# MLP of a pass taken in the next pass instead of two passes later, in a recommendation tower on one core

**Profile.** One profiled execution on the slowest core, in us unless ns is written; L12 is line 12 of the kernel. 1 busy time (PEld: TensorE's weight loads), 2 busy tenths in 40 slices (PEclk: granted clock), 3 DMA queues, 4 the chain that ended last, 5 costly groups with the idle time before them and its releaser, 6 DMA issues.

```text
span 398.0 us, 10609 instructions
## 1 busy us (share of the span) xinstructions
PE 339.4 (85%) x4208; PEld 319.3 (80%) x4208; DVE 237.6 (60%) x174; ACT 154.3 (39%) x254; POOL 259.4 (65%) x269
## 2 busy tenths in 40 slices
PE   0188667598759999999999999999999999988666
PEld 0187557597759998999899989998999899878564
DVE  4299984297625883698359744975487656521111
ACT  1167433134323354434533444354534352233212
POOL 5788887777777777777777777777777776001200
PEclk9999989699989999999999999999999999999969
DMA  4999646455655434764366445564564545001300
GB/s 73 255 256 276 182 94 123 146 122 123 86 177 119 117 82 112 168 123 100 94 172 140 94 86 169 125 113 98 168 129 105 99 144 131 2 2 40 106 8 0
DMA packets 50021, 47.31 MB, mean 119 GB/s; under 512 B 21100, under 2 KB 43908, under 8 KB 49998
## 3 DMA queue, kind: packets, MB, share of 16 engines
q1 hardware_dynamic: 41598, 29.89, 33.2%
q0 software_dynamic: 8384, 17.09, 16.3%
q10 hardware_dynamic: 16, 0.01, 0.0%
HBM read 38.09 MB, written 8.86 MB: 118 GB/s over the span
## 4 chain that ended last, share of the span: by engine, by line
PE 64%; POOL 21%; issue 7%; DMA 3%; ACT 2%; SPq 2%; DVE 0%; ACTq 0%; POOLq 0%
PE ring L692 30%; POOL emb L397 21%; PE zps L704 11%; PE ring L710 6%; PE ring L681 5%; PE ring L711 5%; PE ring L712 5%; PE ring L742 2%; DMA emb<-tbl,idx 1%; DMA bounce<-zb 1%; SPq L239 1%; SPq L247 1%; ACT xt L549 1%; DMA idx<-ids 0%; ACT h L577 0%
## 5 line engine op out<-in xcount | busy, mean ns | idle before, releaser
L397 POOL DMA_INDIRECT emb<-tbl,idx x256 | 254.9, 996 | 79.9 <-issue 76.8
L446 DVE TENSOR_TENSOR onehot<-ids_wide,row_of 128x2048 fp32r<-128x2048 int32 x80 | 179.6, 2282 | 56.9 <-PE ring L692 47.0
L692 PE MATMUL ring<-onehot,table 128*128 128x256 f32 (+1 forms) x1280 | 172.7, 292 | 27.0 <-DVE table L480 18.8
L692 PEld LDWEIGHTS ring<-onehot,table 128*128 128x128 f32 (+1 forms) x1280 | 162.5, 197 | 33.6 <-issue 22.5
L560 ACT COPY xt<-ring 128x256 f32<-128x256 f32 x80 | 54.8, 685 | 106.5 <-PE ring L692 101.6
L704 PEld LDWEIGHTS zps<-xt 128*54 128x54 f32 x2048 | 54.7, 131 | 11.1 <-issue 5.2
L704 PE MATMUL zps<-xt 128*54 128x54 f32 x2048 | 58.5, 216 | 5.1 <-DVE zb L432 2.7
L549 ACT COPY xt<-ring 128x512 f32<-128x512 f32 (+1 forms) x80 | 46.5, 644 | 15.2 <-PE ring L681 14.6
L681 PE MATMUL ring<-ident,emb 128*128 128x128 f32 x272 | 38.7, 281 | 14.6 <-DMA emb<-tbl,idx 13.7
L681 PEld LDWEIGHTS ring<-ident,emb 128*128 128x128 f32 x272 | 30.9, 143 | 17.4 <-issue 13.5
L710 PE MATMUL ring<-zs_hi,w_hi 117*128 117x256 f32 (+2 forms) x128 | 38.0, 296 | 5.1 <-DVE zs_lo L474 5.1
(11 more groups left out here) (38 smaller groups left out, 152.5 us busy)
## 6 DMA issues: line engine op xcount, KB each, us to landing
ids_wide<-ids_rows SPq DMA_DIRECT2D x80, 128.0 KB, 4.2
bounce<-zb SPq DMA_DIRECT2D x32, 182.2 KB
emb<-tbl,idx POOLq DMA_INDIRECT x256
zb<-tbl SPq DMA_DIRECT2D x7, 448.0 KB
bounce<-zb SPq DMA_DIRECT2D x30, 87.8 KB
zs<-bounce SPq DMA_DIRECT2D x77, 27.0 KB
zs<-tbl SPq DMA_DIRECT2D x3, 448.0 KB
emb<-dense SPq DMA_DIRECT2D x16, 64.0 KB
```

The costliest lines, as they stand in the source:

```text
L397: pool.indirect_dma_start(emb[:, k, x, :], None, tables[f], bass.IndirectOffsetOnAxis(ap=idx[:, k, f:f + 1].bitcast(U32), axis=0),).then_i ...
L446: nc.vector.tensor_tensor(onehot[:, t % BUFS, :, :], ids_wide[:, t % SLOTS, :].unsqueeze(1).to_broadcast([P, TC, NS]), row_of[:].unsqueeze ...
L692: last = nc.tensor.matmul(ps[:, 0:NS], table[0:kk, t, h, c, :], onehot[0:kk, t % BUFS, c, :], start=(c == 0 and h == 0), stop=(c == TC - 1 ...
```

**Timings so far.**

- time, median of 3 (range): 400.19 us (399.26 to 400.98)
- the profiled execution's own time; its span: 399.88 us; 398.0 us
- TensorE busy: 339.4 us (85%)
- GpSimd busy: 259.4 us (65%)
- VectorE busy: 237.6 us (60%)
- ScalarE busy: 154.3 us (39%)
- mean granted TensorE clock, share of full speed: 0.973

**Reference program.**

```python
T = jnp.concatenate([dense[:, None, :], embs], axis=1)     # 2048 x 27 x 128
Z = jnp.einsum('bnd,bmd->bnm', T, T)
z = Z[:, iu0, iu1]                                         # 351 pairs
h = jnp.concatenate([z, r_dense], axis=1)                  # 2048 x 479
h = jnp.maximum(h @ W_top1 + b_top1, 0.0)                  # 512
h = jnp.maximum(h @ W_top2 + b_top2, 0.0)                  # 256
y = h @ W_top3
```

**Change tried.**

`LAG` becomes 1: pass `i` runs the MLP of pass `i - 1`. The split of `zs` moves from the end of the products of tile 0 to after lookup 7. In passes two to seven both halves of layer 1 come after the lookups, and the turns of tile 1 come after layer 2. In the last pass all products come first, then the MLP of the pass before; the MLP of the last pass follows. The second buffer for the last `zs` is gone.

```diff
-LAG = 2
+LAG = 1
+    SPLIT_AFTER = 7
-        "second": OPEN + LOOKS[2:] + TURN1,
-        "steady": OPEN + LOOKS[2:BUFS] + LAST[0:1] + LOOKS[BUFS:] + TURN1 + LAST[1:],
-        "last": OPEN + LOOKS[2:BUFS] + LAST[0:1] + LOOKS[BUFS:] + LAST[1:] + TURN1,
+        "steady": OPEN + LOOKS[2:] + LAST[:3] + TURN1 + LAST[3:],
+        "last": OPEN + LOOKS[2:] + TURN1 + LAST,
...
 # VectorE, one_pass
-                    if mlp and t == BUFS + 1:
-                        split_h1(i, 0)
...
-                if not last:
-                    make_onehot(i + 1, 0)
-                    make_onehot(i + 1, 1)
-                take_z(dve, nc.vector.tensor_copy, 0, i, 0, 0)
-                if not last:
-                    make_onehot(i + 1, 2)
-                if mlp:
-                    split_h1(i, 1)
-                take_z(dve, nc.vector.tensor_copy, 0, i, 0, 2)
                 if not i_is(i, 0):
                     split_zs(i)
                 if not last:
-                    place_dense(i)
+                    make_onehot(i + 1, 0)
+                if mlp and not last:
+                    split_h1(i, 0)
+                take_z(dve, nc.vector.tensor_copy, 0, i, 0, 0)
+                if not last:
+                    make_onehot(i + 1, 1)
+                if mlp and not last:
+                    split_h1(i, 1)
+                take_z(dve, nc.vector.tensor_copy, 0, i, 0, 2)
+                if not last:
+                    make_onehot(i + 1, 2)
                 take_z(dve, nc.vector.tensor_copy, 0, i, 1, 0)
+                place_dense(i)
                 take_z(dve, nc.vector.tensor_copy, 0, i, 1, 2)
...
 # ScalarE, one_pass
-                    if mlp and t == BUFS - 1:
-                        take_l1(i, 0)
+                    if not i_is(i, 0) and t == SPLIT_AFTER:
+                        split_zs(i)
+                early = mlp and not last
+                if early:
+                    take_l1(i, 0)
...
 # TensorE, one_pass
-                    if mlp and t == BUFS - 1:
-                        layer(i, ("l1", 0))
-                if not last:
+                early = mlp and not last
+                if early:
+                    layer(i, ("l1", 0))
+                if i_is(i, 0):
                     for g in range(RING):
                         turn(i, 1, g)
 
                 pe.wait_ge(ring_taken, fill_number(i, ("look", NT - 1)) + 1)
                 products(i, 0, 0)
                 products(i, 0, 1)
-                if not last:
+                if i_is(i, 0):
                     for g in range(RING, TG):
                         turn(i, 1, g)
-                if mlp:
+                if early:
                     layer(i, ("l1", 1))
                 products(i, 0, 2)
                 products(i, 0, 3)
-                if mlp:
+                if early:
                     layer(i, ("l2",))
-                if last:
-                    layer(i, ("l3",))
+                if not i_is(i, 0):
                     for g in range(TG):
                         turn(i, 1, g)
+                if early:
+                    layer(i, ("l3",))
 
                 pe.wait_ge(ring_taken, fill_number(i, ("turn", 1, TG - 1)) + 1)
-                products(i, 1, 0)
-                products(i, 1, 1)
-                if mlp and not last:
-                    layer(i, ("l3",))
-                products(i, 1, 2)
-                products(i, 1, 3)
+                for u in range(UNITS):
+                    products(i, 1, u)
+                if last:
+                    for what in LAST:
+                        layer(i, what)
```

More of the change, by code:

```diff
@@ L102, in kind_of @@
     def kind_of(i):
-        return {0: "first", 1: "second", PASSES - 1: "last"}.get(i, "steady") if isinstance(i, int) else "steady"
+        return {0: "first", PASSES - 1: "last"}.get(i, "steady") if isinstance(i, int) else "steady"
     def fill_number(i, what):
@@ L221, in dlrm_tower @@
         POOL_WRITES, POOL_READS = 2, 4
-        late_zs = emb[:, 0, :, :].rearrange("p f d -> p (f d)")[:, 0:C1 * NS].rearrange("p (c s) -> p c s", s=NS)
-        def zs_of(i):
-            return late_zs if i_is(i, PASSES - 1) else zs
         def written_before(i):
@@ L246, in read_bounce @@
                 diagonal = flat[:, shift * QS:shift * QS + NF * step].rearrange("j (n x) -> n j x", x=step)
-                eng.dma_start(zs_of(i)[row:row + n1 - n0, chunk, :].rearrange("n (j s) -> n j s", s=QS),
+                eng.dma_start(zs[row:row + n1 - n0, chunk, :].rearrange("n (j s) -> n j s", s=QS),
                               diagonal[n0:n1, :, 0:QS]).then_inc(done, 16)
@@ L329, in bounce_in @@
                     sp.wait_ge(bias_step, 1)
-                elif i_is(i, PASSES - 1):
-                    sp.wait_ge(bias_step, 2)
                 else:
@@ L358, in _ @@
             one_pass(1)
-            with sp.Fori(LAG, PASSES - 1) as i:
+            with sp.Fori(2, PASSES - 1) as i:
                 one_pass(i)
@@ L420, in _ @@
             pool.wait_ge(pool_written, 16 * POOL_WRITES)
-            pool.wait_ge(bias_step, 2)
+            pool.wait_ge(zs_lo_made, PASSES - 1)
             read_bounce(pool, PASSES - 1, READ[-POOL_READS:], pool_read)
@@ L463, in place_dense @@
                 dve.wait_ge(ring_taken, fill_number(i, ("turn", 1, TG - 1)) + 1)
-                if not i_is(i, 0) and not i_is(i, PASSES - 1):
+                if not i_is(i, 0):
                     dve.wait_ge(zs_lo_made, i)
                 for k in range(TILES):
-                    nc.vector.tensor_copy(zs_of(i)[:, ZC, :].rearrange("p (j k g) -> p k j g", j=GROUP, k=TILES)[:, k],
+                    nc.vector.tensor_copy(zs[:, ZC, :].rearrange("p (j k g) -> p k j g", j=GROUP, k=TILES)[:, k],
                                           xt[:, k, :, 0].rearrange("p (g j) -> p j g", j=GROUP)
@@ L473, in split_zs @@
                 dve.wait_ge(zs_hi_made, i)
-                nc.vector.tensor_tensor(zs_lo[:], zs_of(i - 1)[:, :, :], zs_hi[:].bitcast(F32), ALU.subtract
+                nc.vector.tensor_tensor(zs_lo[:], zs[:, :, :], zs_hi[:].bitcast(F32), ALU.subtract
                                         ).then_inc(zs_lo_made, 1)
@@ L507, in one_pass @@
                 if not last:
-                    place_dense(i)
+                    make_onehot(i + 1, 0)
[9 more added lines that the diff above has]
+                    make_onehot(i + 1, 2)
                 take_z(dve, nc.vector.tensor_copy, 0, i, 1, 0)
+                place_dense(i)
                 take_z(dve, nc.vector.tensor_copy, 0, i, 1, 2)
                 if last:
[L513 to L516, removed]
+                    split_h1(i, 0)
+                    split_h1(i, 1)
+                    split_zs(PASSES)
             for e in range(2):
@@ L529, in _ @@
             one_pass(0, mlp=False, last=False)
-            one_pass(1, mlp=False, last=False)
             with dve.Fori(LAG, PASSES - 1) as i:
@@ L536, in _ @@
                     split_h1(i, what[1])
-                if (i, what) == (PASSES, LAST[1]):
-                    split_zs(i)
         @block.scalar
@@ L597, in split_zs @@
                 act.wait_ge(dense_placed, TILES * i)
-                nc.scalar.copy(zs_hi[:], zs_of(i - 1)[:, :, :]).then_inc(zs_hi_made, 1)
+                nc.scalar.copy(zs_hi[:], zs[:, :, :]).then_inc(zs_hi_made, 1)
             def piece_to_hi(n):
@@ L620, in one_pass @@
                         take_turns(i, 0, TURNS_AFTER[t])
-                    if mlp and t == BUFS - 1:
-                        take_l1(i, 0)
                     if i_is(i, 0) and BUFS + t < len(PIECES):
                         piece_to_hi(BUFS + t)
-                if not last:
+                    if not i_is(i, 0) and t == SPLIT_AFTER:
[4 more added lines that the diff above has]
+                if i_is(i, 0):
                     take_turns(i, 1, range(RING))
-                if i_is(i, 0):
                     act.wait_ge(bias_step, 1)
                 take_z(act, nc.scalar.copy, 1, i, 0, 1)
-                if not last:
+                if i_is(i, 0):
                     take_turns(i, 1, range(RING, TG))
-                if mlp:
+                if early:
                     take_l1(i, 1)
                 take_z(act, nc.scalar.copy, 1, i, 0, 3)
+                if early:
+                    take_l2(i)
                 if not i_is(i, 0):
-                    split_zs(i)
-                if mlp:
-                    take_l2(i)
-                if last:
-                    take_l3(i)
-                    take_turns(i, 1)
-                take_z(act, nc.scalar.copy, 1, i, 1, 1)
-                if mlp and not last:
-                    take_l3(i)
-                take_z(act, nc.scalar.copy, 1, i, 1, 3)
+                    take_turns(i, 1)
+                if early:
+                    take_l3(i)
+                take_z(act, nc.scalar.copy, 1, i, 1, 1)
+                take_z(act, nc.scalar.copy, 1, i, 1, 3)
+                if last:
+                    for what in LAST:
```

(5 more changed lines are left out.)

**Predicted.** The prediction took TensorE to bound the middle passes (busy 40.88 of 41.00 us), with slack in the second pass's wait for gathered rows. Its terms, +2.4 + 7 - 10.6, gave -1.2 us: 398 us, range 392 to 405.

**After the run.** The edit saved 3.2% of the run time.

The changed kernel takes 387.38 us (median of four runs, 387.31 to 387.75) against 400.11 us (399.26 to 400.98): ratio 0.9684, 95% interval 0.9662 to 0.9706. The forecast was 398 us, range 392 to 405.

A forecast was written before the change was run, and what follows sets the result against it.

The forecast's parts named there:

- +2.4 us at the start of the third pass: Start of third pass: its first turns done 2.4 us later because the second pass takes on one MLP.
- +7 in five middle passes: Passes three to seven: new waits for ScalarE's copies and for layer 1's input cost 7 us in all.
- -10.6 in the last pass: Last pass: 9.6 us of MLP and 1 us of waits inside it go.
- nothing in the rest: Behind the last product: the MLP before last stays hidden under the final bounce and the tail keeps its length.
- the case that layer 1 seldom waits: Whole kernel: if the split seldom delays layer 1, the change gains near 2.5 us instead of 1.2.
- an MLP is about 9.6 us: TensorE's work per MLP: 72 products of 0.12 us and a third layer of 0.95, about 9.6 us.
- the wait for gathered rows hides it in the second pass: Second pass: the added MLP moves its end from about 108 to 115 us, where gathers would have held it anyway.
- 0.9 us each for ScalarE's copies of the turns of tile 1: Passes three to seven: products wait until ScalarE has copied all five turns, 0.9 us of idle TensorE a pass.
- 0.5 us each for a late input of layer 1: Passes three to seven: layer 1 needs this pass's bounce, ready about when the ten lookups end; 0.5 us a pass.
- the later turns of tile 1 make no wait for gathers: Tile-1 gathers: delayed some 9 us each, but GpSimd is busy 31.21 of 41.00 us, so no wait expected.
- the strongest way to a slower time: Bounce: reads land 2 us later than counted, layer 1 waits in six passes, and the time is 409 us.

**Why the prediction was wrong.**

The forecast was 398 us (392 to 405); the kernel takes 387.38 us, 12.7 us less than the 400.11 of before. The direction was right, the size was not. The sum of the forecast had four terms: +2.4 us at the start of the third pass, +7 in five middle passes, -10.6 in the last pass and nothing in the rest, together -1.2. Measured between the two profiles they are +0.85, -0.42, -12.33 and -0.50, together -12.4. Of the 11.2 us between the two sums, 7.4 are the second term. The forecast also named -2.5 for the case that layer 1 seldom waits; with all its 2.5 us for that wait gone the sum would have been -3.7, still far from -12.4.

The main cause of the outcome: the last pass no longer holds an MLP. It begins at nearly the same time as before (320.43 us against 320.00), and behind its products the same follows as before, in 32.57 us against 33.07: the bounce through DRAM with one MLP under it, then the last MLP. So what leaves the last pass is won in full, and that pass fell from 44.93 to 32.60 us. The MLP went to the second pass. Behind that pass TensorE had waited 3.58 us for gathered rows and had then worked at a lower clock, and with the MLP put in, the third pass has its first tile turned only 0.85 us later. With this MLP cut out again the changed kernel takes 387.07 us, which cannot be told from 387.38. The same cut in the fifth pass gives 387.11 us, so this time alone does not place the slack in the second pass; the start of the third pass does.

Both parts of the change are needed. The order of the last pass alone, on the kernel before, gave 397.42 us: two MLPs then follow the products before the last one, only one fits under the bounce, and the split of the last MLP's input comes at 378.13 instead of 367.20 us. The changed kernel with its last pass ordered like its middle passes gave 395.37 us: the MLP stays in the last pass, and TensorE then waits 16.74 us for the bounce with nothing to do. The two gains are 2.7 and 4.7 us; the whole change wins 12.7.

Step by step:

- That an MLP is about 9.6 us, and that the wait for gathered rows hides it in the second pass: right. What was left of it at the start of the third pass was forecast as 2.4 us late and measured as 0.85 (the last turn of tile 0 starts at 119.92 us before and at 120.77 after). The missing part is the clock. Before, TensorE stood idle 3.58 us for rows, and the granted clock was 0.59 of full speed in the 3.8 us that followed (1.2 GHz for most of them), so that a lookup took 3.52 us instead of 2.16; after, there is no such wait and the clock is 1.00. At full clock that turn would have come near 118.6 us before, an estimate from the two lookups, and 2.2 us of delay would be left. The Trainium skill says in "TensorE: Matmul & The Clock Gate", What's actually happening, that the throttled state is the default and activity releases it; the trace agrees, with 0.59 when work resumed after the idle stretch and 0.96 in the 4 us behind that. The forecast priced the wait and not the slow products behind it.
- That the five middle passes lose 7 us (0.9 us each for ScalarE's copies of the turns of tile 1, 0.5 us each for a late input of layer 1): this is the step that failed. They lost nothing: the last pass begins at 320.43 us against 320.00, so 0.4 us of the 0.85 even went. The new waits are there and smaller than counted: 0.61 us a pass (0.41 and 0.20) for ScalarE's copies, and a wait of 0.70 us for layer 1 in one pass only, which took 41.83 us where the others take 40.8 to 40.9. What was left out altogether is the other side of the same move. In the old order the first half of layer 1 stood between two lookups and VectorE waited 3.25 us for its result; its next five one-hots took 11.07 us in a row, and the lookups behind them went at 2.08 us each instead of 1.94. That is 1.0 us a pass by the seven lookups. With only this half of layer 1 moved behind the lookups, the kernel before took 395.44 us, 4.4 us less, and a middle pass 40.33 us instead of 41.1: 0.7 to 0.8 us a pass, enough to pay for the new waits. In 41.00 us of a middle pass TensorE was busy 40.88, and the forecast took that for work that nothing could shorten; the lookups that VectorE's one-hots held back count as busy too (14.50 us of the 14.60 in which the seven ran).
- That 10.6 us go in the last pass: 12.33 went. With the MLP left in it but its order changed, that pass took 41.05 us against 44.93. Of these 3.9 us, 1.8 were also won where only the first half of layer 1 moved behind the lookups (43.12 us), and 2.1 are shorter waits around the third layer and the turns (1.02 and 1.57 us before, 0.16 and 0.33 then). Taking the MLP out as well gives the other 8.5.
- That the rest behind the last product keeps its length: nearly, 32.57 us against 33.07.
- That the later turns of tile 1 make no wait for gathers: TensorE has none behind the second pass, and with one gather in sixteen left out the changed kernel took 387.80 us, no less. GpSimd does wait now, up to 1.95 us before one gather a pass, and its last gather starts 2.0 us later (337.26 against 335.26 us). The margin is thin. With one MLP cut from 72 products to 6 in the fifth pass it took 387.11 us, as if nothing had been cut, and TensorE waited 0.95 and 0.65 us for rows in the next passes; with the gathers thinned as well, the same cut gave 382.37 us. GpSimd's busy time of 31.2 us in a pass of 41 looked like ten us of room; an issue of 0.945 us is followed by 0.30 us idle, and 32 of them take 40.0 us.
- That the strongest way to a slower time is layer 1 waiting for late reads in six passes: it waited in one, for 0.70 us.

What stays open: why the run-to-run spread is so much wider with an MLP cut and all gathers kept (385.65 to 388.48 us with the cut in the second pass, 384.69 to 388.58 in the fifth) than in the changed kernel (387.31 to 387.75). The slower runs go with a lower mean granted clock: with the cut in the second pass 0.976 and 0.972 in the two runs below 386 us, 0.963 and 0.964 in the two above 388. Waits for gathered rows that come at a varying time would fit, and were not tried.

**What to carry to other kernels.**

Ask of each piece of work what stands behind it: work in the part behind the last load is paid in full, and work in a stretch that waits for loads is nearly free, so moving an equal piece from one to the other can win all of it. At the end, look at what covers the last latency: here one MLP under the last bounce leaves TensorE 4.76 us idle, two do not fit, and with none it waits 16.74 us. Count both sides of a reordering, the waits that it makes and the waits that it ends, and divide a block of instructions by its count: 2.08 us against 1.94 for the same lookup showed a delay that TensorE's idle time did not. Before taking an engine's idle share for room, multiply the distance from issue to issue by the number of issues.

**What the runs showed of the hardware.**

One gather of a steady pass in GpSimd's timeline of the kernel before, and the next:

```profile
204.49 0.95 POOL L397 DMA_INDIRECT emb<-tbl,idx  x1 [0.30 <-issue]
205.74 0.94 POOL L397 DMA_INDIRECT emb<-tbl,idx  x1 [0.30 <-issue]
```

Gathers of 128 rows issued by GpSimd go out 1.25 us apart in the steady passes (0.945 us busy, 0.30 us idle each), so 32 set a floor of 40.0 us for a pass while GpSimd's busy share is three quarters. TensorE's granted clock was 1.00 up to a wait of 3.58 us, 0.59 in the 3.8 us behind it; with an MLP cut out, behind waits of 0.95 us in the third and the sixth pass, it stayed at 1.00, and the lookup there took its usual 2.15 us.
